# First expert gates on three quarters of the tokens between attention and router, and router ranks for three row blocks ahead of the fourth

### What does this kernel compute?

```python
def _L0_ffn_ref(hidden_states, gate_w, gate_up_w, down_w):
    x = hidden_states.reshape(-1, h)
    router_logits = x @ gate_w.T
    probs = jax.nn.softmax(router_logits.astype(jnp.float32), axis=-1)
    topw, sel = jax.lax.top_k(probs, TOP_K)            # TOP_K = 2, E = 8, F = 512
    topw = topw / jnp.sum(topw, axis=-1, keepdims=True)
    combine = jnp.sum(jax.nn.one_hot(sel, E, dtype=x.dtype) * topw[..., None], axis=1)
    gu = jnp.einsum('th,efh->etf', x, gate_up_w)
    gate, up = (gu[..., :F], gu[..., F:])
    hact = up * jax.nn.gelu(gate, approximate=False)
    expert_out = jnp.einsum('etf,ehf->eth', hact, down_w)
    out = jnp.einsum('eth,te->th', expert_out, combine)

x = x + jnp.tanh(g_xattn[0]) * _L0_xattn_ref(_layernorm(x), ctx_1024, ...)   # 16 heads of 8
x = x + jnp.tanh(g_ffn[0]) * _L0_ffn_ref(_layernorm(x), ...)
```

### Which lines change?

The first four gate blocks of expert 0 and block 0 of expert 1 are computed in two parts: columns 0 to OWN (336 tokens) after the output projection of the last row block, and the other 112 tokens once they are transposed and split. `keep_warm(9)` goes; `keep_warm(2)` behind the transposition stays and writes another bank. The gates of experts 0 and 1 get eight banks that are distinct but for two, so that only gates 2 and 3 of expert 1 wait for a GELU. Block 1 of expert 1 goes to the bank of the router's logits, behind their reading; `spread_first` and the products of ups wait accordingly. VectorE does the maximum, comparisons and ranks of row blocks 0 to 2 ahead, the comparisons while the last block's layer norm waits for GpSimd, and then those of block 3 alone; the final steps over all four blocks are as before.

```diff
--- before.py
+++ after.py
@@ -47,7 +47,7 @@
 NB = 3
 FT = F // 128
 OWN = (NR - 1) * RT
-COMB_MADE = 11
+LOGITS_MADE, COMB_MADE = 9, 18
 ROWS = 128
 
 
@@ -164,7 +164,7 @@
         xT_ps = max_ps[:, 1, :]
         gate_banks = [score_ps[:, 0, :], score_ps[:, 1, :]]
         up_banks = [score_ps[:, 2, :], misc_ps[:, :], max_ps[:, 2, :]]
-        first_banks = gate_banks + up_banks[0:2]
+        first_banks = [gate_banks + [up_banks[0], o_ps[:, :]], up_banks[1:3] + gate_banks]
         out_banks = gate_banks + up_banks[0:2]
 
 
@@ -613,14 +613,13 @@
             act.wait_ge(xT_done, 3)
             nc.scalar.activation(xnT[:, OWN:TOK], xT_ps[:, OWN:TOK], ACT.Copy).then_inc(xT_saved, 1)
             nc.scalar.activation(x_high[:, OWN:TOK], xT_ps[:, OWN:TOK], ACT.Copy).then_inc(xT_saved, 1)
-            act.wait_ge(router_step, 2)
+            act.wait_ge(router_step, LOGITS_MADE)
             nc.scalar.activation(pr[:, :, :], logits[:, :, :], ACT.Exp).then_inc(logits_exp, 1)
             nc.scalar.activation(scratch[:, :], tanh_g[:, 0:1], ACT.Gelu)
             act.wait_ge(pv_done, PV_ALL)
-            for j in range(FT):
-                gelu(0, 0, j, first_banks)
-            for j in range(FT):
-                gelu(1, 1, j)
+            for e in range(2):
+                for j in range(FT):
+                    gelu(e, e, j, first_banks[e])
             weights_copy(GATE, 2, 0)
             act.wait_ge(combT_done, 1)
             nc.scalar.activation(combT[0:2 * E, :], max_ps[0:2 * E, 1, 0:TOK], ACT.Copy).then_inc(combT_saved, 1)
@@ -681,14 +680,14 @@
                     nc.vector.tensor_scalar(xn[:, r, :], src[:, r, :], mean_var[:, r, 0:1], rstd[:, r:r + 1],
                                             ALU.subtract, ALU.mult).then_inc(xn_ready, 1)
 
-            def attended(turn, first, end):
+            def attended(turn, first, end, between=None):
 
                 for r in range(first, end):
                     dve.wait_ge(wo_done, r + 1)
                     nc.vector.scalar_tensor_tensor(x1[:, r, :], token_banks[r][0:RT, :], tanh_g[0:RT, 0:1],
                                                    x_sb[:, r, :], ALU.mult, ALU.add).then_inc(x1_ready, 1)
                 dve.wait_ge(x1_ready, end)
-                layer_norm(x1, turn, first, end)
+                layer_norm(x1, turn, first, end, between)
 
             def k_rest(b, n, bank):
 
@@ -805,6 +804,7 @@
             last_but_one(NU - 2)
             dve.wait_ge(tanh_ready, 1)
             attended(2, 0, NR - 1)
+            nc.vector.memset(zeros.bitcast(f32), 0.0).then_inc(zeros_ready, 1)
             invert(NU - 2, 0, ring(NU - 2, TAIL + 1), (TAIL + 1) % 3)
             invert(NU - 1, 1, ring(NU - 2, TAIL + 2), (TAIL + 2) % 3)
             dve.wait_ge(max_taken, ring(NU - 2, TAIL + 2) + 1)
@@ -817,11 +817,7 @@
                 nc.vector.tensor_tensor(x_low[:, first:end], xnT[:, first:end], x_high[:, first:end].bitcast(f32),
                                         ALU.subtract).then_inc(x_split, 1)
 
-            nc.vector.memset(zeros.bitcast(f32), 0.0).then_inc(zeros_ready, 1)
             x_rest(0, OWN, 3)
-            attended(3, NR - 1, NR)
-            x_rest(OWN, TOK, 5)
-
 
             steps = [0]
 
@@ -830,20 +826,36 @@
                 ins.then_inc(router_step, 1)
                 dve.wait_ge(router_step, steps[0])
 
-            dve.wait_ge(logits_done, NR)
             raw = max_ps[0:RT, 2, 0:NR * E].rearrange("t (r e) -> t r e", r=NR)
             big = [RT, NR, E]
-            serial(nc.vector.reduce_max(row8[:, 0, :], raw, AX.X))
-            serial(nc.vector.tensor_tensor(logits[:, :, :], raw, bc(row8[:, 0, :].unsqueeze(2), big), ALU.subtract))
-
-            cube = [RT, NR, E, E]
-            other, own = bc(logits[:, :, :].unsqueeze(2), cube), bc(logits[:, :, :].unsqueeze(3), cube)
-            serial(nc.vector.tensor_tensor(equal, other, own, ALU.is_equal))
-            serial(nc.vector.tensor_tensor(greater, other, own, ALU.is_gt))
-            serial(nc.vector.tensor_tensor(equal, equal, bc(before[:, :, :].unsqueeze(1), cube),
-                                           ALU.mult))
-            serial(nc.vector.tensor_tensor(greater, greater, equal, ALU.add))
-            serial(nc.vector.tensor_reduce(rank[:, :, :], greater, AX.X, ALU.add))
+
+            def less_max(first, end):
+
+                dve.wait_ge(logits_done, end)
+                serial(nc.vector.reduce_max(row8[:, 0, first:end], raw[:, first:end, :], AX.X))
+                serial(nc.vector.tensor_tensor(logits[:, first:end, :], raw[:, first:end, :],
+                                               bc(row8[:, 0, first:end].unsqueeze(2), [RT, end - first, E]), ALU.subtract))
+
+            def compare(first, end):
+                cube = [RT, end - first, E, E]
+                other, own = [bc(logits[:, first:end, :].unsqueeze(k), cube) for k in (2, 3)]
+                serial(nc.vector.tensor_tensor(equal[:, first:end], other, own, ALU.is_equal))
+                serial(nc.vector.tensor_tensor(greater[:, first:end], other, own, ALU.is_gt))
+
+            def ranks(first, end):
+                cube = [RT, end - first, E, E]
+                serial(nc.vector.tensor_tensor(equal[:, first:end], equal[:, first:end],
+                                               bc(before[:, :, :].unsqueeze(1), cube), ALU.mult))
+                serial(nc.vector.tensor_tensor(greater[:, first:end], greater[:, first:end], equal[:, first:end], ALU.add))
+                serial(nc.vector.tensor_reduce(rank[:, first:end, :], greater[:, first:end], AX.X, ALU.add))
+
+            less_max(0, NR - 1)
+            attended(3, NR - 1, NR, lambda: compare(0, NR - 1))
+            ranks(0, NR - 1)
+            x_rest(OWN, TOK, 5)
+            less_max(NR - 1, NR)
+            compare(NR - 1, NR)
+            ranks(NR - 1, NR)
             dve.wait_ge(logits_exp, 1)
             serial(nc.vector.scalar_tensor_tensor(comb[:, :, :], rank[:, :, :], 1.5, pr[:, :, :], ALU.is_lt, ALU.mult))
             serial(nc.vector.tensor_reduce(row8[:, 3, :], comb[:, :, :], AX.X, ALU.add))
@@ -1139,10 +1151,10 @@
             def last_max(n, turn):
                 max_scores(3, 1, 1, n, ring(NU - 2, turn), turn % 3)
 
-            def keep_warm(times):
+            def keep_warm(times, bank=o_ps):
 
                 for _ in range(times):
-                    nc.tensor.matmul(o_ps[:, 0:128], den_sel[:, :], den_sel[:, :], start=True, stop=True)
+                    nc.tensor.matmul(bank[:, 0:128], den_sel[:, :], den_sel[:, :], start=True, stop=True)
 
             for t in range(LAST_RUN):
                 last_max(AHEAD + t, t)
@@ -1182,13 +1194,6 @@
             pe.wait_ge(ffn_loaded, 16 * (1 + 2 * E))
             pe.wait_ge(max_taken, ring(NU - 2, TAIL + 1) + 1)
             route(0, NR - 1)
-            project_out(NR - 1, FIRST_NORM + NU)
-            keep_warm(9)
-            transpose_tokens(NR - 1, NR, NR)
-            keep_warm(2)
-            pe.wait_ge(xT_saved, 4)
-            route(NR - 1, NR)
-
             def product3(out, w_high, w_low, high, low, start=True, stop=True):
 
                 nc.tensor.matmul(out, w_high, high, start=start, stop=False, skip_group_check=True)
@@ -1200,6 +1205,9 @@
 
             def gate(par, j, banks=gate_banks):
                 product3(banks[j % len(banks)][:, 0:TOK], *parts(GATE, par, j), x_high, x_low).then_inc(gate_done, 1)
+
+            def gate_part(par, j, first, end):
+                return product3(first_banks[par][j][:, first:end], *parts(GATE, par, j), x_high[:, first:end], x_low[:, first:end])
 
             def spread_weight(e, par):
 
@@ -1216,16 +1224,28 @@
                                             ident[0:RT, 0:RT], start=True, stop=True)
                 last.then_inc(bc_done, 1)
 
-            pe.wait_ge(x_split, 2)
-            pe.wait_ge(weights_low, 1)
-            for j in range(FT):
-                gate(0, j, first_banks)
+            project_out(NR - 1, FIRST_NORM + NU)
+            pe.wait_ge(x_split, 1)
             pe.wait_ge(weights_low, 2)
             for j in range(FT):
-                pe.wait_ge(gelu_ready, j + 1 if j < 2 else FT + j - 1)
-                gate(1, j)
-                if j == 1:
-                    spread_first()
+                gate_part(0, j, 0, OWN)
+            pe.wait_ge(x1_ready, NR)
+            gate_part(1, 0, 0, OWN)
+            transpose_tokens(NR - 1, NR, NR)
+            keep_warm(2, max_ps[:, 0, :])
+            pe.wait_ge(xT_saved, 4)
+            route(NR - 1, NR)
+            pe.wait_ge(x_split, 2)
+            for j in range(FT):
+                gate_part(0, j, OWN, TOK).then_inc(gate_done, 1)
+            gate_part(1, 0, OWN, TOK).then_inc(gate_done, 1)
+            pe.wait_ge(router_step, LOGITS_MADE)
+            gate(1, 1, first_banks[1])
+            spread_first()
+            pe.wait_ge(gelu_ready, 1)
+            gate(1, 2, first_banks[1])
+            pe.wait_ge(gelu_ready, 2)
```

(2 more changed lines are left out.)

### What does the profiler show before the change?

How to read it: one execution, slowest core, us unless ns; L and a number is a source line. 1 busy time by engine, 2 the same in 40 slices (tenths; PEclk the granted TensorE clock), 3 DMA queues, 4 the chain that set the end, 5 groups by cost and what they waited for, 6 DMA issues and landing times.

```text
span 287.1 us, 8051 instructions
## 1 busy us (share of the span) xinstructions
PE 275.0 (96%) x2826; PEld 223.7 (78%) x2826; DVE 214.3 (75%) x419; ACT 182.1 (63%) x370; POOL 97.9 (34%) x114
## 2 busy tenths in 40 slices
PE   7988999999999999999999998999979999999994
PEld 2465778878888887887887888887778879999962
DVE  4678597887977979679788797798446788888761
ACT  2636586677776777578667775466716877776500
POOL 3598732152043033233215201023610655554200
PEclk9999799999999999999999999999999999999999
DMA  7397943961990991693396199300000000000001
GB/s 252 105 203 202 216 107 125 228 191 36 246 259 3 239 240 58 169 243 126 110 243 186 40 218 277 121 0 2 2 2 0 1 0 2 0 1 0 0 0 32
DMA packets 9924, 32.19 MB, mean 112 GB/s; under 512 B 2576, under 2 KB 3088, under 8 KB 9904
## 3 DMA queue, kind: packets, MB, share of 16 engines
q1 hardware_dynamic: 9472, 31.60, 42.7%
q10 hardware_dynamic: 432, 0.33, 0.4%
HBM read 13.26 MB, written 0.23 MB: 47 GB/s over the span
## 4 chain that ended last, share of the span: by engine, by line
PE 86%; DVE 7%; DMA 2%; ACT 1%; issue 1%; POOL 1%; SPq 0%; DVEq 0%; ACTq 0%
PE max_ps L969 16%; PE score_ps L949 15%; PE o_ps L983 14%; PE misc_ps L937 8%; PE misc_ps L931 6%; PE score_ps L1194 3%; PE score_ps L1196 3%; PE score_ps L1195 3%; DVE part_max L706 2%; PE o_ps L1280 2%; PE o_ps L1194 2%; PE o_ps L1195 2%; PE o_ps L1196 2%; PE max_ps L992 2%; PE misc_ps L1107 1%; PE max_ps L999 1%
## 5 line engine op out<-in xcount | busy, mean ns | idle before, releaser
L706 DVE TENSOR_REDUCE part_max<-max_ps 112x1 f32<-112x512 f32 (+1 forms) x192 | 117.4, 671 | 33.4 <-PE max_ps L969 31.7
L517 ACT ACTIVATE probs<-score_ps 128x448 f32<-128x448 f32 x192 | 92.3, 545 | 16.6 <-PE score_ps L949 16.4
L969 PE MATMUL max_ps<-kx,qx 96*112 96x512 f32 (+1 forms) x192 | 82.3, 434 | 2.2 <-DVE part_max L706 1.1
L949 PEld LDWEIGHTS score_ps<-qx,kx 104*128 104x128 f32 (+1 forms) x384 | 69.7, 189 | 10.8 <-issue 2.1
L949 PE MATMUL score_ps<-qx,kx 104*128 104x224 f32 (+1 forms) x384 | 74.3, 278 | 0.6 <-DVE qx L725 0.4
L983 PE MATMUL o_ps<-probs,v_sb 128*32 128x112 f32 (+1 forms) x1536 | 44.5, 261 | 0.6 <-ACT probs L517 0.6
L969 PEld LDWEIGHTS max_ps<-kx,qx 96*112 96x112 f32 x192 | 33.9, 177 | 8.8 <-issue 4.9
L983 PEld LDWEIGHTS o_ps<-probs,v_sb 128*32 128x32 f32 (+1 forms) x1536 | 36.4, 110 | 3.1 <-ACT probs L517 0.8
L366 POOL TENSOR_TENSOR k_low<-k_full,k_high 128x512 fp32r<-128x512 f32 (+1 forms) x21 | 26.2, 1251 | 30.7 <-ACT k_full L500 30.4
L401 POOL TENSOR_TENSOR o_norm<-o_sb,inv_den 128x112 f32 (+1 forms) x15 | 6.3, 423 | 75.8 <-DVE inv_den L732 75.8
L512 ACT ACTIVATE v_sb<-misc_ps 128x512 f32<-128x512 f32 x24 | 14.4, 602 | 27.4 <-PE misc_ps L937 27.4
(11 more groups left out here) (177 smaller groups left out, 367.2 us busy)
## 6 DMA issues: line engine op xcount, KB each, us to landing
kx<-k_high SPq DMA_DIRECT2D x60, 187.5 KB, 5.0
kx<-k_low SPq DMA_DIRECT2D x30, 187.5 KB, 4.9
ctx_sb<-in_ctxT SPq DMA_DIRECT2D x7, 750.0 KB, 5.7
gu_sb<-in_guT SPq DMA_DIRECT2D x8, 512.0 KB, 4.9
dn_sb<-in_dnT SPq DMA_DIRECT2D x8, 256.0 KB, 5.1
ctx_sb<-in_ctxT SPq DMA_DIRECT2D x2, 256.0 KB, 4.2
kx<-k_high SPq DMA_DIRECT2D x4, 123.5 KB, 2.3
kx<-k_high SPq DMA_DIRECT2D x4, 64.0 KB, 2.0
```

The source lines that it names most:

```text
L517: nc.scalar.activation(probs[:, (KT * h + t) % 8, :], score_ps[:, t % 3, 0:SC // 2], ACT.Exp, scale=SCALE).then_inc(exp_done, 1)
L706: nc.vector.reduce_max(part_max[:, p, c:c + 1], max_ps[0:PC, bank, 0:size], AX.X).then_inc(max_taken, turns)
L949: last = nc.tensor.matmul(score_ps[0:m, t % 3, GC * g:GC * g + GC], kx[0:KR, 2 * par + h, g, 128 * t:128 * t + m], qx[0:KR, par, 2 * h + g ...
L969: nc.tensor.matmul(max_ps[0:PC, bank, 0:size], qx[0:MR, par, 2 * h + p // 2, PC * (p % 2):PC * (p % 2) + PC], kx[0:MR, slot, p // 2, start ...
```

### What were the times without the change?

| what | before |
|---|---|
| time, median of 3 runs | 287.26 us (287.11 to 287.62) |
| profiled execution's own time | 288.83 us |
| span of the profiled execution | 287.1 us |
| granted TensorE clock, mean | 0.994 |
| PE busy (matmuls) | 275.0 us (96%) |
| DVE busy | 214.3 us (75%) |
| ACT busy | 182.1 us (63%) |
| POOL busy | 97.9 us (34%) |
| share of PE in the chain that ended last | 86% |

### What happened to the run time?

About level: a run takes 0.46% less time than it did.

The changed kernel takes 286.28 us (median of 9 runs, 285.84 to 287.02), the kernel before 287.61 us beside it (median of 9, 287.11 to 287.99): a ratio of 0.9954, interval 0.9938 to 0.9971, so 0.8 to 1.8 us less, 1.3 us in the middle.

The account below looks back on a forecast made before the run. Expert 0's start was held bounded by TensorE's six gates ahead of the weight spread and by ScalarE's unbroken row; the spread gains 1.4 us, ScalarE only 0.9, which TensorE keeps: 287.26 less 0.9 gives 286.4 us, range 285.9 to 287.2.

Parts of the forecast that it names:

- both times (220.7 and 220.07): Start of expert 0: TensorE spreads its weights after six full gates, about 220.7 us, though combine weights are there at 220.07.
- the spread at 219.2: Expert 0's weights: eleven VectorE operations of about 0.22 us remain, so combine weights come near 219.2 and the spread starts there.
- Its 1.4 us: TensorE at expert 0: the spread of weights starts at 219.2 instead of 220.7, claimed as 1.4 us earlier.
- eight GELUs at 0.45 us = 3.6: ScalarE: eight GELUs run without the gap, at 0.45 us each, to about 222.5 instead of 223.4.
- a first start 0.2 us later: ScalarE: the first GELU starts 0.2 us later than 218.58, since exp and the table load follow the later logits.
- an end 0.9 us earlier than before: ScalarE: GELUs end about 222.5 instead of 223.4, so the copies of hact start about 0.9 us earlier than 225.80.
- the gap was put down to the shared banks: ScalarE's GELUs: the shared banks made the gap; without it eight GELUs end about 222.5 instead of 223.4.
- the early gates were to hold the transposition back, by 0.25 us: TensorE after attention: five partial gates, 2.4 us from 213.0, move the transposition from 215.19 to about 215.45.
- Behind the GELUs ScalarE is the bound: Expert 0: copies of hact start about 0.9 us earlier; VectorE's subtractions and GpSimd's splits move with them.
- Prices of narrow products: TensorE gates: products estimated at 0.16 us on 336 columns and 0.10 on 112, against 0.20 on 448.
- The strongest way to the other side: Narrow products cost 0.20 us, sixth gate at 220.4, VectorE extras cost more than saved: 287.9 us; chance of slower 0.09.
- The shift is kept to the end: Behind the copies, subtractions and splits of expert 0, TensorE is the bound and keeps the 0.9 us shift.

### Why was the prediction right, and where it was not?

Forecast were 286.4 us from 287.26, 0.9 us less; measured are 286.28 us beside 287.61, 1.3 us less (0.8 to 1.8 by the interval), and 1.18 us less by the trace from the end of attention on. The direction and the range held. The steps one by one:

- **Main cause: the spread of expert 0's weights starts at the later of two events, and the change moves both.** One is TensorE's queue, with six gates ahead of the spread; the other is VectorE's combine weights. Times here and below are counted from the start of the last reciprocal of attention. Before, the queue was free at 9.89 us and the combine weights were made at 9.42. The change brought them to 8.53 and 8.56, and the spread started at 8.61. Each part alone is lost on the other: with the early gates and the old router the spread starts at 9.48, with the new router (three row blocks compared ahead) and the old gates at 10.05, with the new router and the new banks but whole gates at 10.03. At the third down product of expert 0, from which TensorE sets the pace, the whole change is 1.10 us ahead; of these the early gates with the old router keep 0.31, and the two others lose 0.18 and 0.13 us against the kernel before. In these three and the kernel before, the third down comes 10.54 to 10.65 us behind the spread, whatever else differs. The prediction named both times (220.7 and 220.07) and forecast the spread at 219.2, which is 8.55 from the reciprocal, beside 8.61 measured. Its 1.4 us were off in the start that they were counted from: the spread before starts at 220.54 and not at 220.7 (from which 219.2 would be 1.5), and came 1.28 us earlier. That neither half would do much alone it did not say outright.

- **What the spread delays: the last two GELUs.** Their gates stand behind the spread in TensorE's queue. Whenever the spread is late, the GELUs end 2.85 to 2.96 us behind it (12.75 before for a spread at 9.89). In the changed kernel the row of eight has no hole: 3.56 us from its first start at 8.07 to 11.63. It is a close fit: the last gate's last product starts at 219.66 and its record ends at 220.02, and the last GELU starts at 220.08. So an earlier spread would bring nothing more by this way. What bounds the start of expert 0 now is ScalarE's own row, from exp and the table load (first at 6.42 and 6.66) over the eight GELUs to the copies of hact. The prediction had eight GELUs at 0.45 us = 3.6, a first start 0.2 us later (0.14 measured) and an end 0.9 us earlier than before; it ended 1.12 earlier. The missing 0.22 us are 0.06 in the first start, 0.04 in the row, and 0.12 in the sum itself: 218.58 + 0.2 + 3.6 is 222.38, where it wrote 222.5.

- **A wrong reason inside a right sum: the gap was put down to the shared banks.** A kernel with all the new banks but whole gates has the gap of 0.91 us in the row of GELUs all the same, and takes 287.55 us, ratio to before 0.9999. What makes the gap is the order of TensorE's queue, spread before gates 2 and 3 of expert 1. In the kernel before, gate 2 starts 0.81 us behind the spread, and in the one with the new banks too; its shared bank was free by then, as the GELU that reads it ran from 220.28 to 220.85 and the gate started at 221.35. The shared banks cost something elsewhere: the fifth gate started 0.38 us behind the product ahead of it (218.88 and 219.26) instead of 0.20, as it waited for the first GELU, and so the spread stood 0.18 us later. The new banks remove that wait and hold the early gates; what they add within the whole change was not measured alone.

- **A second wrong reason: the early gates were to hold the transposition back, by 0.25 us.** It came 0.19 us later, but because of VectorE; that the size nearly fits is luck. The prediction let the fifteen early products start at 213.0, 2.35 us from the reciprocal; they started at 2.10, and the last of them at 4.34, so that they ended in time. The new router without any early gate shows the same 0.19 us (4.73 against 4.54), the early gates with the old router show none (4.55). Of the 0.19 us, 0.07 stand already at the residual add of the last block (2.46 against 2.39 us behind the reciprocal), 0.05 in GpSimd's power step, which takes 0.60 us beside the comparisons and 0.55 without them, and 0.07 between that step and the normalisation, which starts at 213.37, behind the second comparison's end at 213.24. Why the residual add is later stays open.

- **Behind the GELUs ScalarE is the bound, as forecast.** The changed kernel with one more copy (0.51 us from its start to the next one's) on ScalarE is 0.49 us longer; with 0.46 us more on TensorE, ahead of expert 0's ups, it is 0.12 us longer. So TensorE had some 0.3 us in hand there. The reason is the way over GpSimd: its two splits start when ScalarE's copies allow, and the VectorE subtraction beside them takes 1.72 us and ends 0.48 us behind them, where two such subtractions take 1.23 us together later in the loop. In six of the seven kernels, the one before among them, the pair of subtractions ends 0.48 or 0.49 us behind the splits, and only with the work added on TensorE 1.02 us. In the kernel before, the profile's chain goes over TensorE's ups and VectorE instead; the same 0.49 us there says that the splits held the pair up too, but how much TensorE had in hand in that kernel was not measured. The Trainium skill, page "GPSIMD Engine Reference", section "Specifications", says that GpSimd's interface to SBUF is shared with VectorE and contended by VectorE instructions with two SBUF inputs; these subtractions have two, and this trace agrees: with one input from PSUM, VectorE's product at 223.23 takes 0.62 us beside the same splits.

- **Prices of narrow products.** Estimated were 0.16 us on 336 columns and 0.10 on 112; measured 0.154 and 0.111. The strongest way to the other side, narrow products at the full 0.20 us, did not come about. That 112 columns cost 0.111 us and not a third of the price of 336 is a floor that the rows show without its cause: in the attention of the kernel before a pair of products on 224 columns takes 0.22 us (58.01 to 58.23), so 224 columns cost the same 0.11 each. The Trainium skill, page "TensorE: Matmul & The Clock Gate", section "LDWEIGHTS (loading the stationary operand)", puts a weight load at its columns over 1.2 in ns, by which 128 columns are an estimated 107 ns; each of these products has a weight load of its own, and the 0.111 us of the trace lie 4% above it.

- **The shift is kept to the end.** The change is 1.12 us ahead at the end of the GELUs, 1.18 at the copies of hact, 1.10 at the third down product of expert 0, 1.18 at ScalarE's copy of the result: nothing is given back in the stretch that TensorE bounds. That step of the prediction holds.

### What carries over to other kernels?

Where an instruction waits for a semaphore behind other work in its queue, its start is the later of the queue and the semaphore. List both times: if they lie close together (here 0.47 us), an earlier queue alone is worth at most that distance (0.41 us measured) and an earlier semaphore alone nothing (or the other way round), and the two have to be moved together. Then look for what bounds next: here it was ScalarE's row of GELUs, and 1.28 us at the spread became 1.12 at its end. An idle gap on an engine is put down to the instruction that ended it, and then to what stood ahead of that one in its own queue, before buffers are blamed. The chain of releases named no split of GpSimd, although one subtraction took 1.72 us beside it and ended behind it. Such a hold-up shows in two ends that keep their distance from kernel to kernel (here 0.48 to 0.49 us) while the starts move.

### What did the runs show of the hardware?

A split of the fixed work into a wide and a narrow part costs little more than the whole: 0.154 + 0.111 = 0.265 us against 0.20 for one product, 0.06 us each, fifteen times, of which the wide halves ran in a wait. Attention, the same in all seven kernels but for one operation of 0.17 us, ended anywhere within 1.6 us (209.04 to 210.65 us), so a difference of two spans says little about a local change; landmarks taken from a common point repeat to 0.01 us (first GELU 8.07 in four kernels, end of the GELUs 11.63, 11.64, 11.64). Over the 232 products behind the third down they do not: that stretch takes 50.68 to 51.05 us.
